# A graph network's last stage: additions and centring moved into PSUM, normalisation at full width

## The diff under test

The values of a batch are put together in one of four PSUM banks. TensorE multiplies the scaled sums by the identity in float32 into the bank, and adds the bias with a bf16 matmul over 3 partitions (the bias split in three bf16 parts, made once by VectorE ahead of the edges of layer 2). ScalarE takes relu(-out) out of the bank. GpSimd forms the residual term in two operations (it was one of VectorE). TensorE adds it to the bank by the identity. VectorE takes the statistics and the centring out of the bank, and normalises with two operations of 512 columns in place of eight of 64. The lags change: statistics 4 back, normalising 5, the store 7, the inverse deviation 5. GpSimd's two additions fall away.

```diff
+        v_p = bank[0:4]
-            staged(sp, (8, store_out, 4), (0, load_x1, 4))
+            staged(sp, (7, store_out, 4), (0, load_x1, 4))
-            def add_bias(b, u, i):
-                pool.wait_ge(S["o_sc"], b + 1)
-                nc.gpsimd.tensor_tensor(nodes(b), nodes(b), b1r[:, :].unsqueeze(1).broadcast_to([P, 8, D]), ALU.add).then_inc(S["o_b"], 1)
-
-            def add_x1(b, u, i):
-                pool.wait_ge(S["o_y"], b + 1)
+            def with_x1(b, u, i):
+
+                pool.wait_ge(S["o_neg"], b + 1)
+                pool.wait_ge(s_x1in[u], 16 * (i + 1))
+                if not first(b):
+                    pool.wait_ge(S["o_z"], b - 1)
                 held(pool)
-                nc.gpsimd.tensor_tensor(nodes(b), nodes(b), xdt[u].rearrange("p (n f) -> p n f", f=D), ALU.add).then_inc(S["o_z"], 1)
-
-            staged(pool, (4, add_x1, 2), (1, add_bias, 2))
+                nc.gpsimd.tensor_scalar(xdt[u % 2], xds[u % 2], omslo, None, ALU.mult).then_inc(S["o_t"], 1)
+                pool.wait_ge(S["o_t"], b + 1)
+                nc.gpsimd.tensor_tensor(xdt[u % 2], xdt[u % 2], xin[u], ALU.add).then_inc(S["o_y"], 1)
+            staged(pool, (2, with_x1, 4))
...
-                act.wait_ge(S["o_b"], b + 1)
+                act.wait_ge(S["o_v"], b + 1)
...
-                nc.scalar.activation(xds[u].rearrange("p (n f) -> p n f", f=D), accn[:, bass.ds(8 * b, 8), 0:D], ACT.Relu, scale=-1.0).then_inc(S["o_neg"], 1)
+                nc.scalar.activation(xds[u % 2], v_p[u][:, :], ACT.Relu, scale=-1.0).then_inc(S["o_neg"], 1)
...
-            staged(act, (6, inverse_deviation, 2), (2, negative_part, 2), (0, scale_sum, 2))
+            staged(act, (5, inverse_deviation, 2), (2, negative_part, 4), (0, scale_sum, 2))
...
+            V.memset(ones3, 1.0)
+            V.memset(bsel, 0.0)
+            link(V.tensor_copy(brest, b1r[:, :]))
+            for part in range(3):
+                link(V.tensor_copy(bparts, brest))
+                V.scalar_tensor_tensor(bsel, bparts, ident[:, part:part + 1], bsel, ALU.mult, ALU.add)
+                link(V.tensor_tensor(brest, brest, bparts, ALU.subtract))
+            V.tensor_copy(bias3.rearrange("p (n f) -> p n f", f=D), bsel[0:3, :].unsqueeze(1).broadcast_to([3, BATCH, D]))
...
-                V.scalar_tensor_tensor(xdt[u % 2], xds[u % 2], omslo, xin[u], ALU.mult, ALU.add).then_inc(S["o_y"], 1)
-
             def statistics(b, u, i):
 
                 dve.wait_ge(S["o_z"], b + 1)
-                if not first(b):
-                    dve.wait_ge(S["o_out"], b - 1)
+                held(dve)
                 for n in range(BATCH):
-                    last = V.bn_stats(stats[u][:, n, :], at(accn, BATCH * b + n)[:, :, 0:D].rearrange("p n f -> p (n f)"))
+                    last = V.bn_stats(stats[u % 2][:, n, :], v_p[u][:, n * D:(n + 1) * D])
                 last.then_inc(S["o_st"], 1)
...
-                for n in range(BATCH):
-                    last = V.tensor_scalar(x1s[u][:, n * D:(n + 1) * D], at(accn, BATCH * b + n)[:, :, 0:D].rearrange("p n f -> p (n f)"),
-                                           mv[u % 2][:, n, 0:1], inv[u % 2][:, n:n + 1], ALU.subtract, ALU.mult)
-                last.then_inc(S["o_out"], 1)
-
-            staged(dve, (7, normalise, 4), (3, with_x1, 4), (5, statistics, 2))
+                y = x1s[u].rearrange("p (n f) -> p n f", f=D)
+                V.tensor_tensor(y, v_p[u][:, :].rearrange("p (n f) -> p n f", f=D),
+                                mv[u % 2][:, :, 0].unsqueeze(2).broadcast_to([P, BATCH, D]), ALU.subtract).then_inc(S["o_cen"], 1)
+                dve.wait_ge(S["o_cen"], b + 1)
+                V.tensor_tensor(y, y, inv[u % 2].unsqueeze(2).broadcast_to([P, BATCH, D]), ALU.mult).then_inc(S["o_out"], 1)
+
+            staged(dve, (4, statistics, 4), (5, normalise, 4))
...
+            def values(b, u, i):
+                pe.wait_ge(S["o_sc"], b + 1)
+                if not first(b, 4):
+                    pe.wait_ge(S["o_cen"], b - 3)
+                held(pe)
+                v = v_p[u][:, :].rearrange("p (n f) -> p n f", f=D)
+                T.matmul(v, ident, accn[:, bass.ds(8 * b, 8), 0:D], start=True, stop=False, skip_group_check=True)
+                T.matmul(v_p[u][:, :], ones3, bias3, start=False, stop=True, skip_group_check=True).then_inc(S["o_v"], 1)
+
+            def residual(b, u, i):
+                pe.wait_ge(S["o_y"], b + 1)
+                T.matmul(v_p[u][:, :], ident, xdt[u % 2], start=False, stop=True, skip_group_check=True).then_inc(S["o_z"], 1)
+            staged(pe, (3, residual, 4), (0, values, 4))
```

More of the change, by code:

```diff
@@ L215, in gnn_kernel @@
         epst, omslo = cb.take(1), cb.take(1)
+        ones3 = cb.take(P // 2, 3).bitcast(BF16)
+        bias3 = cb.take(4 * D, 3).bitcast(BF16)
+        bparts = cb.take(D // 2).bitcast(BF16)
+        brest = cb.take(D)
+        bsel = cb.take(D)
         rows3_w = [cb.take(8 * R) for _ in range(2)]
@@ L233, in gnn_kernel @@
         rc_ready q_ready w_ready captured fix_row fix_pe fix_q fix_a fix_store deg_max dinv_sqrt z1 z z_sum z_cen z_sq
-        z_sum2 z_var z_std z_rstd x1_t x1_tc hsp hs_out hs_acc x1m p3_clear o_sc o_b o_neg o_y o_z o_st o_mv o_ln o_inv o_out""".split()
+        z_sum2 z_var z_std z_rstd x1_t x1_tc hsp hs_out hs_acc x1m p3_clear o_sc o_v o_neg o_t o_y o_z o_st o_mv o_ln o_inv o_cen o_out""".split()
         S = {n: sem("s_" + n) for n in names}
@@ L748, in negative_part @@
             def negative_part(b, u, i):
-                act.wait_ge(S["o_b"], b + 1)
+                act.wait_ge(S["o_v"], b + 1)
                 if not first(b):
                     act.wait_ge(S["o_y"], b - 1)
-                held(act)
-                nc.scalar.activation(xds[u].rearrange("p (n f) -> p n f", f=D), accn[:, bass.ds(8 * b, 8), 0:D], ACT.Relu, scale=-1.0).then_inc(S["o_neg"], 1)
+                nc.scalar.activation(xds[u % 2], v_p[u][:, :], ACT.Relu, scale=-1.0).then_inc(S["o_neg"], 1)
             def inverse_deviation(b, u, i):
@@ L1074, in _ @@
             dve.wait_ge(ph[1]["added"], STEPS)
-            def with_x1(b, u, i):
-                dve.wait_ge(S["o_neg"], b + 1)
-                dve.wait_ge(s_x1in[u], 16 * (i + 1))
-                if not first(b):
-                    dve.wait_ge(S["o_z"], b - 1)
-                V.scalar_tensor_tensor(xdt[u % 2], xds[u % 2], omslo, xin[u], ALU.mult, ALU.add).then_inc(S["o_y"], 1)
             def statistics(b, u, i):
                 dve.wait_ge(S["o_z"], b + 1)
-                if not first(b):
-                    dve.wait_ge(S["o_out"], b - 1)
+                held(dve)
                 for n in range(BATCH):
-                    last = V.bn_stats(stats[u][:, n, :], at(accn, BATCH * b + n)[:, :, 0:D].rearrange("p n f -> p (n f)"))
+                    last = V.bn_stats(stats[u % 2][:, n, :], v_p[u][:, n * D:(n + 1) * D])
                 last.then_inc(S["o_st"], 1)
@@ L1094, in statistics @@
                 for n in range(BATCH):
-                    last = V.bn_aggr(mv[u][:, n, :], stats[u][:, n, :])
+                    last = V.bn_aggr(mv[u % 2][:, n, :], stats[u % 2][:, n, :])
                 last.then_inc(S["o_mv"], 1)
@@ L1257, in _ @@
             late_turns(ph[1], EARLY // 2 + 1, SETS // 2)
+            pe.wait_ge(S["p3_clear"], 1)
+            def values(b, u, i):
[10 more added lines that the diff above has]
+            staged(pe, (3, residual, 4), (0, values, 4))
 def kernel(x, src, dst, edge_attr_64, edge_weight, L0_gnn_W, L0_gnn_b, L1_gnn_W, L1_gnn_bias, L1_gnn_prelu_w):
```

## The program it belongs to

```python
out = segment_sum(h[src] * norm[:, None], dst) + bias   # norm = dinv[src] * ew * dinv[dst]
y = where(out > 0, out, prelu_w * out)
x = x + y                                               # x is the output of the first normalisation
m = mean(x, axis=-1); v = var(x, axis=-1)
result = (x - m) / sqrt(v + 1e-5)
```

## The kernel as it stood

| what | value |
|---|---|
| median of three runs | 1834.6 us (1834.33 to 1837.57) |
| the profiled execution's own time, and its span | 1837.09 us, 1835.3 us |
| busy share of the span: PE, DVE, ACT, POOL | 54%, 76%, 49%, 65% |
| granted TensorE clock, mean over the span | 0.741 of full speed |
| last stage (DMA 0.33 busy from 1590 to 1830 us) | about 245 us for 49 batches |

### One profiled run, no edit

One profiled execution on the slowest core, in us unless ns is written; L12 is line 12 of the kernel. 1 busy time (PEld: TensorE's weight loads), 2 busy tenths in 40 slices (PEclk: granted clock), 3 DMA queues, 4 the chain that ended last, 5 costly groups with the idle time before them and its releaser, 6 DMA issues.

```text
span 1835.3 us, 57953 instructions
## 1 busy us (share of the span) xinstructions
PE 982.5 (54%) x16034; PEld 861.0 (47%) x16034; DVE 1393.5 (76%) x3746; ACT 907.0 (49%) x2770; POOL 1196.0 (65%) x1193
## 2 busy tenths in 40 slices
PE   0546777877777789376751455544444499300000
PEld 0335666766666778265541444444444488300000
DVE  2458999989889899899951454545554599699999
ACT  0277666666666433277772333333333323566663
POOL 0777777777777078555547777777777557744442
PEclk9978888888888999656675666666666699755555
DMA  2135555555455434266643444444444443233332
GB/s 59 37 66 116 123 129 122 126 119 124 117 119 121 107 94 103 85 198 204 201 167 73 103 101 110 100 109 101 109 101 108 100 111 103 79 103 112 105 112 81
DMA packets 278228, 204.61 MB, mean 111 GB/s; under 512 B 94470, under 2 KB 246461, under 8 KB 278142
## 3 DMA queue, kind: packets, MB, share of 16 engines
q1 hardware_dynamic: 238078, 167.44, 32.2%
q0 software_dynamic: 25088, 25.74, 8.3%
q10 hardware_dynamic: 14976, 10.39, 2.2%
HBM read 125.32 MB, written 77.73 MB: 111 GB/s over the span
## 4 chain that ended last, share of the span: by engine, by line
POOL 34%; DVE 22%; issue 21%; ACT 5%; PE 5%; DMA 4%; DVEq 3%; SPq 3%; POOLq 2%; ACTq 0%
POOL work L552 20%; POOL work L511 7%; POOL acc L302 6%; DVE work L1105 4%; DVE work L1090 3%; DMA work<-in_x 2%; DVE work L962 2%; PE bank L1161 2%; DVE work L1095 2%; DVEq L297 1%; DVE onehot L906 1%; DVE acc L1026 1%; ACT acc L640 1%; POOL work L540 1%; DVE work L963 1%
## 5 line engine op out<-in xcount | busy, mean ns | idle before, releaser
L1161 PE MATMUL bank<-steprow,onehot 128*128 128x65 bf16 (+1 forms) x14208 | 585.4, 207 | 315.7 <-DVE onehot L906 287.8
L1161 PEld LDWEIGHTS bank<-steprow,onehot 128*128 128x128 bf16 x14208 | 556.2, 107 | 344.8 <-DVE acc L302 190.6
L511 POOL DMA_INDIRECT work<-in_x,idx_now x392 | 425.0, 1084 | 166.4 <-issue 113.8
L552 POOL DMA_INDIRECT work<-hs_dram,idx_now x392 | 380.4, 970 | 132.8 <-issue 119.1
L906 DVE TENSOR_SCALAR onehot<-node_of,rel 128x512 bf16<-128x512 bf16 x768 | 254.6, 373 | 0.2 <-issue 0.2
L734 ACT ACTIVATE work<-work,ewe 128x64 f32<-128x64 f32 x392 | 98.9, 335 | 308.2 <-DMA work<-hs_dram,idx_now 308.2
L302 POOL TENSOR_TENSOR acc<-acc,work 128x260 f32 (+1 forms) x208 | 168.6, 810 | 118.5 <-ACT work L667 62.0
L934 DVE TENSOR_TENSOR work<-work 128x520 f32<-128x520 f32 x98 | 67.7, 691 | 233.5 <-ACT work L604 233.4
L302 DVE TENSOR_TENSOR acc<-acc,bank 128x260 f32 (+1 forms) x384 | 160.9, 419 | 60.2 <-issue 50.6
L927 DVE TENSOR_SCALAR onehot<-node_of,rel 128x512 bf16<-128x512 bf16 x416 | 200.7, 559 | 1.6 <-PE bank L1161 1.2
L667 ACT ACTIVATE work<-bank 128x260 f32<-128x260 f32 (+1 forms) x208 | 78.3, 385 | 157.2 <-PE bank L1161 126.0
(11 more groups left out here) (183 smaller groups left out, 1792.3 us busy)
## 6 DMA issues: line engine op xcount, KB each, us to landing
steprow<-rows_dram SPq DMA_DIRECT2D x488, 97.5 KB
rows_dram<-work SPq DMA_DIRECT2D x98, 390.0 KB, 3.8
x_dram<-work SPq DMA_DIRECT2D x49, 256.0 KB, 2.0
hs_dram<-work SPq DMA_DIRECT2D x49, 256.0 KB, 2.2
work<-x_dram SPq DMA_DIRECT2D x49, 256.0 KB, 2.7
work<-in_ef SPq DMA_DIRECT2D x97, 128.0 KB
work<-in_x SPq DMA_DIRECT2D x48, 256.0 KB, 2.8
out<-work SPq DMA_DIRECT2D x48, 256.0 KB, 2.2
```

The costliest lines, as they stand in the source:

```text
L511: nc.gpsimd.indirect_dma_start(g1[u][:, o:o + D], None, x[:, :], bass.IndirectOffsetOnAxis(ap=idx_now[u][:, n:n + 1], axis=0)).then_inc(s_ ...
L552: nc.gpsimd.indirect_dma_start(g3[u][:, n * D:(n + 1) * D], None, hs_d[:, :], bass.IndirectOffsetOnAxis(ap=idx_now[u][:, n:n + 1], axis=0) ...
L1161: last = T.matmul(u[:, q, 0:cols], onehot[:, n, t, q * P:(q + 1) * P], steprow[:, 4 * v + n, t, part, 0:cols], start=(t == 0 and part == 0 ...
```

## A guess before measuring

VectorE bounded the kernel at 4.9 us a turn; afterwards several engines would come close, giving 3.6 us. 49 x (4.9 - 3.6) = 64 us saved, less about 4, is 60 us: 1775 us, range 1753 to 1802.

## Timing with the edit

Change in run time: +6.2%.

The changed kernel takes 1949.5 us (1946.95 to 1953.4 in four runs) against 1835.1 us: a ratio of 1.062, interval 1.060 to 1.064. It is slower by 114 us.

A forecast was written before the change was run, and what follows sets the result against it.

The forecast's parts named there:

- the loops between the engines: Waits among engines in the last stage, about 10 us over four banks, were claimed to be no tighter than the engines' work.
- What bounded the kernel before: In the last stage VectorE was taken as the bound, busy 223.2 of 240 us, about 4.9 us a turn.
- The sizes of VectorE's and ScalarE's parts: Last stage, per turn: VectorE 1.10 + 0.64 + 2 x 0.74 = 3.2 us, with extras 3.5; ScalarE 3.0, with waits 3.2.
- The two full-width operations that replace the normalising: On VectorE in the last stage, two operations of 128x512 in place of eight, at 0.74 us each.
- GpSimd's pair: GpSimd's two new operations for the residual term in the last stage, put at 2.0 to 2.5 us a turn.
- The turn of 3.6 us that was forecast: Time per batch expected in the last stage after the change, against 4.9 us before, over 49 batches.
- TensorE's work: Two float32 matmuls and the bias matmul per turn: near 3 us at a mixed clock, about 4 at the low one.
- The way in which it was said that the time could end slower: Low clock, unhidden semaphores and weight loads chain TensorE's parts, ScalarE and GpSimd: over 5 us a turn, about 1850 us; slower 0.07.
- The 4 us for the bias parts, filling and draining: Cost of making the bias parts and of filling and draining, about 4 us, taken off the 64 us saved.

## Looking back

### Why the prediction was wrong

**The main cause: a ring of one turn between TensorE and VectorE.** The change set the lags so that VectorE's statistics waited for the residual matmul of the same turn, its centring came behind the statistics, and the next values matmul, which reuses the bank, waited for that centring. So 2.08 us of residual matmul, 2.9 us of statistics, aggregation, centring and gaps, and 2.07 + 0.6 us of values and bias matmuls went one after the other: 7.57 us in a turn read on the timeline, 7.4 us a batch over the stage, where the kernel before took 5.0. That this is the cause, and not the amount of work, is shown by two kernels with the same operations. With TensorE adding the residual two batches back in place of three, the kernel took 1761.6 us, against 1949.5 us as changed and 1835 us before; with VectorE's two parts in the other order it took 1813.9 us. And 0.6 us a turn of useless work on VectorE cost 28.1 us ahead of the centring, where it lies in the ring, and behind the normalising 3.3 us, which is not clear of the noise.

**The step that failed** was one sentence: that the loops between the engines, "about 10 us over four banks", are no tighter than the work. It divided the latency of one batch by the number of buffers, 2.5 us a turn, and so counted only the waits that the semaphores state. An engine that works in order adds others: VectorE could not centre batch c-4 before it had taken the statistics of batch c-3, and these needed TensorE's newest result. With these in it the loop spans one turn, not four, and takes about 7.5 us. With TensorE's residual lag alone changed from three to two the kernel took 1761.6 us, inside the range of 1753 to 1802 us that was forecast; that it also lies near the forecast of 1775 us is in part luck, since some terms of the sum were off in opposite directions (below).

**What bounded the kernel before** was read rightly: VectorE, at 4.9 us a turn. Its work in the last stage did fall, from 223.2 to 155.5 us. Removing work from the engine that sets the pace gained nothing, as the new order made two engines take turns.

**The sizes of VectorE's and ScalarE's parts** held in the main. The two full-width operations that replace the normalising were put at 0.74 us each; in the changed kernel the centring took 0.65 us and the second one 0.98 on average. The statistics out of PSUM took 1.15 us for eight, against 1.10 out of SBUF. ScalarE was put at 3.0 us a turn and was busy 144.8 / 49 = 2.96. GpSimd's pair was too small: put at 2.0 to 2.5 us, it took 1.56 + 1.26 = 2.82. The turn of 3.6 us that was forecast is longer than the 3.19 us of the kernel with the residual two batches back.

**TensorE's work** of a turn, three matmuls, was put at about 3 us in a mixed clock and about 4 us all at the low one. At the low clock it took 2.08 + 2.07 + 0.60 = 4.75 us. In the changed kernel the granted clock was 0.57, so mostly at the lower of its two levels, with a gap of 2.9 us in each turn. With the residual two batches back it was granted 0.97, and the same matmuls took 1.12 + 0.38 + 1.12 = 2.62 us. So the clock is part of the size: at these lengths the ring would be 2.62 + 2.9 = 5.5 us (an estimate from the two timelines), still longer than the 4.9 us before, but by 0.6 us only. By this estimate about 2 us of the loss of a turn come from the low clock inside the ring. No run held the clock up with the ring closed; in the changed kernel turns, taken from centring to centring, that were granted 0.76 took 7.0 us and turns at 0.50 took 7.5 us. Nor did the low clock make the loss without the ring: with VectorE's two parts in the other order, turns that were granted 0.50 from end to end (single ones, between faster ones) took 4.2 us. The low clock did not come from too much work for TensorE, since the kernel that gives it the same work with less waiting was granted nearly the full clock.

**The way in which it was said that the time could end slower** was a low clock and one chain of over 5 us a turn through TensorE's two parts, ScalarE and GpSimd, for about 1850 us; slower was given a chance of 0.07. A low clock and a serial chain were there, but the chain ran through VectorE and took 7.5 us. GpSimd's 204 us of waiting for the residual matmul were a result of the ring: with four buffers for its output that wait was replaced by one of 206 us for ScalarE, and the time stayed at 1948.3 us. The chain that was named is what sets the pace once the residual is two batches back, but there it spans two turns: 6.38 us, or 3.19 us a turn.

**The 4 us for the bias parts, filling and draining.** The bias parts did not show: the last stage began 0.2 us earlier than before. Filling and draining were put too small: with the residual two batches back the stage took 172.3 us, 16 us more than 49 turns of 3.19 us, where the kernel before took 246.6 us, 9 us more than 49 turns of 4.85 us.

### What to carry to other kernels

When a loop is staged over engines, write for each wait the turn in which the producer does that part, and treat the order inside a turn as waits as well; then follow each cycle and divide its time by the number of turns that it spans. A cycle that spans one turn adds the engines' times up, however many buffers there are. In this profile the ring showed as a stage in which no engine is near full and two engines' busy stretches lie end to end. The largest wait that the table put down to an engine was not on it: useless work at two places of one engine's turn told which waits were slack.

### What was not expected of the hardware

GpSimd's multiplication by a scalar, with one input, took 1.56 us for 128x512 float32, longer than its addition of two tensors (1.17 in the kernel before, 1.26 here). From the start of one to the start of the other it is 1753.82 - 1752.18 = 1.64 us, so it is not the record alone. The Trainium skill, "Perfetto Trace Analysis", section "GPSIMD Engine Instruction", advises to time these by the spacing of their starts; here the two agree to 0.1 us, the gap between them.

VectorE's multiplication with both inputs in SBUF took 0.98 us on average in the changed kernel, where in 46 of 49 turns GpSimd's two-tensor addition was running as it began (as at 1754.65, with the addition from 1753.82 to 1755.08), and 0.69 us in the kernel with the extra work ahead of the centring, where it began later. The centring, with one input in PSUM, lay wholly inside the same addition and took 0.65 us. The Trainium skill, "SBUF — State Buffer", section "Who interferes with whom", says that a VectorE operation with two SBUF inputs contends with a GpSimd one that reads SBUF, and one with a single SBUF input, outside VectorE's two-port modes, doesn't; these numbers agree. The Trainium skill, "SBUF — State Buffer", section "SBUF: two separate sides", says that whichever starts first has the shared ports for the whole instruction, and the other blocks fully. There the trace differs, if GpSimd's spans are to be trusted. With the residual two batches back 46 of 49 multiplications began and ended inside GpSimd's one-input operation (1.56 us long): 26 of them took 0.69 us, as the one at 1694.25 (GpSimd's operation from 1693.67), and the other 20 took longer.

How much longer follows one figure. Each of those 20 ended as if it had started 0.54 us after GpSimd's operation did and then taken 0.69 us; so did the 22 longer ones in the kernel with VectorE's parts in the other order. Beside the addition, in the changed kernel, the figure is 1.12 us in all 46. So VectorE was held for a first part of GpSimd's span, 0.54 of 1.56 us with one input and 1.12 of 1.26 us with two, and not to its end. In the changed kernel the 0.3 us that this costs lay off the ring: with four buffers for GpSimd's output the multiplication took 0.69 us, and the time stayed the same.
